# Expert tiles in column groups behind the weighted sums, and a reordered start, in a fused attention and mixture-of-experts layer

**Profiler page.** How to read it: one execution, slowest core, us unless ns; L and a number is a source line. 1 busy time by engine, 2 the same in 40 slices (tenths; PEclk the granted TensorE clock), 3 DMA queues, 4 the chain that set the end, 5 groups by cost and what they waited for, 6 DMA issues and landing times. The chain is left out here.

```text
span 1660.8 us, 39709 instructions
## 1 busy us (share of the span) xinstructions
PE 1514.0 (91%) x15264; PEld 680.9 (41%) x15264; DVE 1035.0 (62%) x2745; ACT 1318.0 (79%) x1694; POOL 499.6 (30%) x477
## 2 busy tenths in 40 slices
PE   5998997899999999998999999989999999878975
PEld 2555554223334443343444333434444333323554
DVE  6888775988864454545545444454455444578697
ACT  4788776888898888887888888878888889888511
POOL 1322331000023333343443333333334334122143
PEclk9999998999999999999999999999999999999988
DMA  6858766343344455454554455454455554487883
GB/s 200 272 195 260 253 209 200 78 115 91 90 147 135 130 149 137 131 149 125 147 135 135 128 141 140 137 136 131 138 134 145 141 137 130 131 232 227 277 277 130
DMA packets 201091, 265.59 MB, mean 160 GB/s; under 512 B 90961, under 2 KB 158593, under 8 KB 200641
## 3 DMA queue, kind: packets, MB, share of 16 engines
q1 hardware_dynamic: 168256, 171.72, 36.9%
q0 software_dynamic: 24192, 82.86, 16.3%
q10 hardware_dynamic: 8448, 8.39, 1.4%
HBM read 180.56 MB, written 90.46 MB: 163 GB/s over the span
## 5 line engine op out<-in xcount | busy, mean ns | idle before, releaser
L1494 ACT ACTIVATE probs_att<-SC_att 128x1024 f32<-128x1024 f32 (+10 forms) x1306 | 1076.0, 911 | 159.6 <-PE SC_att L1377 151.4
L1403 PE MATMUL O_att<-probs_att,V_att 128*32 128x512 f32 (+7 forms) x8144 | 636.9, 409 | 42.4 <-DVE probs_att L1519 26.9
L1519 DVE TENSOR_TENSOR probs_att<-probs_att,decay 128x128 f32<-128x128 f32 x1024 | 265.0, 287 | 263.5 <-ACT probs_att L1494 259.4
L1403 PEld LDWEIGHTS O_att<-probs_att,V_att 128*32 128x32 f32 x8144 | 177.6, 110 | 199.7 <-issue 117.2
L1334 POOL DMA_INDIRECT ys<-ys_att,back_of_att x144 | 148.4, 1030 | 353.4 <-DVE ys_att L1585 263.2
L1377 PE MATMUL SC_att<-Q,K_turned_att 64*128 64x512 f16 (+7 forms) x1244 | 221.7, 310 | 12.5 <-issue 5.2
L1377 PE MATMUL SC_att<-Q,K 64*128 64x512 f16 (+9 forms) x1154 | 200.5, 301 | 7.6 <-DVE K_turned_att L1506 7.2
L1328 POOL DMA_INDIRECT x<-xn,row_of_att x144 | 140.3, 974 | 119.0 <-ACT probs_att L1494 107.3
L1377 PEld LDWEIGHTS SC_att<-Q,K_turned_att 64*128 64x128 f16 x1244 | 67.1, 94 | 261.1 <-ACT probs_att L1494 170.6
L1322 POOL DMA_INDIRECT x<-w_rows,owner x72 | 73.8, 1025 | 333.5 <-DVE row_of_att L1568 217.6
L699 POOL TENSOR_TENSOR inverse<-qk_tok,inverse 128x512 f16<-128x512 f32 x64 | 76.3, 1201 | 172.2 <-ACT inverse L731 165.0
(11 more groups left out here) (205 smaller groups left out, 1683.4 us busy)
## 6 DMA issues: line engine op xcount, KB each, us to landing
K<-k_stack SPq DMA_DIRECT2D x86, 256.0 KB
Q<-q_stack SPq DMA_DIRECT2D x86, 256.0 KB
x<-ys POOLq DMA_DIRECT2D x32, 512.0 KB, 4.8
x<-in_x SPq DMA_DIRECT2D x24, 512.0 KB, 6.7
k_stack<-inverse SPq DMA_DIRECT2D x96, 128.0 KB
q_stack<-inverse SPq DMA_DIRECT2D x96, 128.0 KB
inverse<-k_stack SPq DMA_DIRECT2D x42, 256.0 KB
inverse<-q_stack SPq DMA_DIRECT2D x42, 256.0 KB
```

Of the source, the lines that this page charges most:

```text
L1403: mm = pe.matmul(O[VW * g:VW * (g + 1), col:col + width * len(mine)], V[par][:, k, :], spans[:, j0:j0 + BPB * (len(mine) - 1) + 1:BPB, :], ...
L1494: nc.scalar.activation(probs[home][:, side + chunk.base:side + chunk.base + chunk.width], SC[:, c % SLOTS, start:start + chunk.width], ACT ...
L1519: v.tensor_tensor(diag, diag, decay[:, head_of(chunk.head), :], ALU.mult).then_inc(faded, 1)
```

**Starting point.**

| | before |
|---|---|
| median of three runs | 1658.49 us |
| profiled execution, own time | 1662.57 us |
| its span in the profile | 1660.8 us |
| TensorE matmuls busy | 1514.0 us, 91% |
| ScalarE busy | 1318.0 us, 79% |
| VectorE busy | 1035.0 us, 62% |
| GpSimd busy | 499.6 us, 30% |
| mean granted TensorE clock | 0.977 of full speed |

**Computes.**

```python
xn = layernorm(x)
q, k, v = split_heads(xn @ W_qkv.T + b_qkv)
probs = softmax(q @ k.T / 4 - slope[h] * abs(i - j))
s = (probs @ v) @ W_out.T + b_out

comb = top2_of_8_experts_in_the_better_group(sigmoid(xn @ router.T), correction_bias)
y_e = (silu(xn @ w_gate[e]) * (xn @ w_up[e])) @ w_down[e]
shared = (silu(xn @ sw_gate) * (xn @ sw_up)) @ sw_down
out = x + s * silu(sum_e(comb[e] * y_e) + shared)
```

**Modification.** In the first stage the transposed first block is taken out of PSUM ahead of the rounding of the weights; the rounding of the q, k, v weights is done in three parts, in the order k, q, v, and TensorE waits for each part where it first uses it. A block's normalization is applied one block ahead instead of two. In the second stage the expert blocks are placed in the steps that end with weighted sums, and are issued after those sums instead of ahead of the step's last scores; gate, up and down are split into four matmuls of 32 weight columns each, in the four column groups that the sums use. The turns remain transposes of the whole array.

```diff
@@ first stage, TensorE @@
-                pe.wait_ge(w_high, 2)
-                pe.wait_ge(w_low, 2)
+                weights(1)
                 k_chunks(0)
                 for j in range(NBLK):
+                    if j == 0:
+                        weights(2)
                     q_chunks(j)
...
@@ first stage, ScalarE @@
+                take_xT(0)
                 act.wait_ge(scaled, 1)
-                high(0, w_qkv[:, 0], raw_qkv)
+                for m in (1, 0, 2):
+                    high(0, w_qkv[:, 0, :, m * D:(m + 1) * D], raw_qkv[:, :, m * D:(m + 1) * D])
                 high(1, w_r[:, 0], raw_r)
-                take_xT(0)
                 high(2, w_gu[:, 0, :, :, E, :], raw_gu[:, :, :, E, :])
-                root(1)
                 for j in range(NBLK):
-                    if j + 2 < NBLK:
-                        root(j + 2)
+                    if j + 1 < NBLK:
+                        root(j + 1)
                         warm_up()
...
@@ first stage, VectorE @@
                 scales(0, 3, 0)
-                low_part(0, w_qkv, raw_qkv)
-                low_part(1, w_r, raw_r)
                 take_xT(0)
...
+                for k, m in enumerate((1, 0, 2)):
+                    cols = slice(m * D, (m + 1) * D)
+                    low_part(0, 1 + k, w_qkv[:, 0, :, cols], w_qkv[:, 1, :, cols], raw_qkv[:, :, cols])
...
                 ln_stats(1)
-                ln_apply(1)
...
-                    if j + 2 < NBLK:
-                        ln_apply(j + 2)
+                    if j + 1 < NBLK:
+                        ln_apply(j + 1)
...
@@ second stage, the plan @@
-            ready = next(st.chunks[0] for s, st in enumerate(STEPS) if (len(st.chunks) > 1 or s % 2 == 1) and ...
+            ready = next(st.chunks[0] for s, st in enumerate(STEPS) if (len(st.chunks) > 1 or s % 2 == 0) and ...
@@ second stage, TensorE: gate_up @@
                     for k, (c, wp, xp) in enumerate(PRODUCTS):
-                        mm = pe.matmul(F[:, n * TILE_IN:(n + 1) * TILE_IN], w_of(i, wp, c, n), xT[:, xp, c, :], start=(k == 0), stop=(k == len(PRODUCTS) - 1))
+                        for g in range(BPB):
+                            mine = slice(VW * g, VW * (g + 1))
+                            mm = pe.matmul(F[mine, n * TILE_IN:(n + 1) * TILE_IN], w_of(i, wp, c, n)[:, mine], xT[:, xp, c, :], start=(k == 0),
+                                           stop=(k == len(PRODUCTS) - 1), skip_group_check=True)
@@ down @@
                     for t in range(2):
-                        mm = pe.matmul(F[:, t * D:(t + 1) * D], hid[:, t * P:(t + 1) * P], w[:, i % 3, WGU:WROW],
-                                       start=True, stop=True)
+                        for g in range(BPB):
+                            mm = pe.matmul(F[VW * g:VW * (g + 1), t * D:(t + 1) * D], hid[:, t * P + VW * g:t * P + VW * (g + 1)], w[:, i % 3, WGU:WROW],
+                                           start=True, stop=True, skip_group_check=True)
@@ the order of TensorE's work @@
                 for s in range(NS):
                     for c in STEPS[s].chunks:
                         if c + SLOTS < NC:
                             scores(c + SLOTS)
...
+                    if s % 2 == 0 or len(STEPS[s].chunks) > 1:
+                        for ready in range(summed, s):
+                            weighted_sum(ready)
+                        summed = s
+                    for c in STEPS[s].chunks:
                         for i in ff_due("turn", c):
                             turn_tile(i)
...
                         for i in ff_due("down", c):
                             down(i)
-                    if s % 2 == 0 or len(STEPS[s].chunks) > 1:
-                        for ready in range(summed, s):
-                            weighted_sum(ready)
-                        summed = s
```

More of the change, by code:

```diff
@@ L516, in store_weights @@
                 def store_weights(e):
-                    sp.wait_ge(w_high, 3 + len(PIECES))
-                    sp.wait_ge(w_low, 3 + len(PIECES))
+                    sp.wait_ge(w_high, 5 + len(PIECES))
+                    sp.wait_ge(w_low, 5 + len(PIECES))
                     sp.wait_ge(loaded, ALL_LOADED)
@@ L553, in _ @@
                 load_x(3)
-                store_xn(1)
                 for j in range(NBLK):
@@ L560, in _ @@
                         load_x(j + 4)
-                    if j + 2 < NBLK:
-                        store_xn(j + 2)
+                    if j + 1 < NBLK:
+                        store_xn(j + 1)
                     if j == 0:
@@ L659, in down, with weights @@
                     mm.then_inc(down_mm, 1)
+                def weights(n):
+                    pe.wait_ge(w_high, n)
+                    pe.wait_ge(w_low, n)
                 pe.wait_ge(raw_in, 16 * len(first_loads))
                 turn(0)
-                pe.wait_ge(w_high, 2)
-                pe.wait_ge(w_low, 2)
+                weights(1)
                 k_chunks(0)
                 for j in range(NBLK):
+                    if j == 0:
+                        weights(2)
                     q_chunks(j)
@@ L670, in _ @@
                         gate_up(j)
+                    if j == 0:
+                        weights(3)
                     values(j)
+                    if j == 0:
+                        weights(4)
                     router(j)
@@ L675, in _ @@
                     if j == 0:
-                        pe.wait_ge(w_high, 3)
-                        pe.wait_ge(w_low, 3)
+                        weights(5)
                         pe.wait_ge(loaded, ALL_LOADED)
@@ L850, in scales, with low_part @@
                     last.then_inc(scaled, 1)
-                def low_part(n, w, raw):
-                    dve.wait_ge(w_high, n + 1)
-                    v.scalar_tensor_tensor(out=w[:, 1], in0=raw, scalar=scale[:, n:n + 1], in1=w[:, 0],
+                def low_part(n, order, high, low, raw):
+                    dve.wait_ge(w_high, order)
+                    v.scalar_tensor_tensor(out=low, in0=raw, scalar=scale[:, n:n + 1], in1=high,
                                            op0=ALU.mult, op1=ALU.subtract).then_inc(w_low, 1)
@@ L865, in low_experts @@
                     c, n = PIECES[k]
-                    dve.wait_ge(w_high, 4 + k)
+                    dve.wait_ge(w_high, 6 + k)
                     v.scalar_tensor_tensor(out=w_gu[:, 1, c, n, 0:E, :], in0=raw_gu[:, c, n, 0:E, :], scalar=scale[:, 3:4],
@@ L937, in _ @@
                 scales(0, 3, 0)
-                low_part(0, w_qkv, raw_qkv)
-                low_part(1, w_r, raw_r)
                 take_xT(0)
-                dve.wait_ge(w_high, 3)
-                v.scalar_tensor_tensor(out=w_gu[:, 1, :, :, E, :], in0=raw_gu[:, :, :, E, :], scalar=scale[:, 2:3],
-                                       in1=w_gu[:, 0, :, :, E, :], op0=ALU.mult, op1=ALU.subtract).then_inc(w_low, 1)
+                for k, m in enumerate((1, 0, 2)):
+                    cols = slice(m * D, (m + 1) * D)
+                    low_part(0, 1 + k, w_qkv[:, 0, :, cols], w_qkv[:, 1, :, cols], raw_qkv[:, :, cols])
+                low_part(1, 4, w_r[:, 0], w_r[:, 1], raw_r)
+                low_part(2, 5, w_gu[:, 0, :, :, E, :], w_gu[:, 1, :, :, E, :], raw_gu[:, :, :, E, :])
                 ln_stats(1)
-                ln_apply(1)
                 dve.wait_ge(loaded, ALL_LOADED)
@@ L949, in _ @@
                 dve.wait_ge(biased, 1)
-                ln_stats(2)
                 for j in range(NBLK):
@@ L960, in _ @@
                         product(j, c)
-                    if j + 3 < NBLK:
-                        ln_stats(j + 3)
+                    if j + 2 < NBLK:
+                        ln_stats(j + 2)
                     if j == NBLK - 1:
@@ L1120, in attend_stage @@
             least = ff_first + i * FF_EACH if part == "turn" else 0
-            ready = next(st.chunks[0] for s, st in enumerate(STEPS) if (len(st.chunks) > 1 or s % 2 == 1) and st.chunks[0] >= ready + apart and ENDS[st.chunks[0]] >= least)
+            ready = next(st.chunks[0] for s, st in enumerate(STEPS) if (len(st.chunks) > 1 or s % 2 == 0) and st.chunks[0] >= ready + apart and ENDS[st.chunks[0]] >= least)
             FF_AT[i][part] = ready
```

**Estimate beforehand.** The prediction took TensorE to bound the kernel where the expert blocks lie. From 1658.5 us it subtracted 21 for the second stage and 2 for the first, giving 1635 us, with a range of 1605 to 1662 us.

**After the run.** About level: a run takes 0.39% more time than it did.

The changed kernel took 1666.34 us, the kernel before 1660.59 us (medians of 42 runs of each). The ratio is 1.0039, with a 95% interval of 1.0028 to 1.0051: slower by 0.4%, about 6 us. One run of the changed kernel fell into a slow state, 2047.23 us at a mean granted clock of 0.653, and is left out of the ratio.

The account below looks back on a forecast made before the run.

Parts of the forecast that it names:

- half of the 40 as kept: Second stage: of 40 us saved on TensorE, half counted as kept, 21 us, since ScalarE may starve for scores.
- The saving: Expert blocks on TensorE: 0.23 us for each of 216 blocks, at most 50 us, say 40 with whole-array turns.
- The part for the block's own change of form: Expert blocks joining the sums on TensorE: each gives up about 0.13 us, taken from gate and up.
- The part for joining two batches of scores: Scores around an expert block on TensorE: joining two batches saves another 0.10 us a block.
- The split itself should cost nothing: Gate and up on TensorE: 48 records at 0.027 us each are again 1.29 us, so no added cost.
- 2 to 3 us from the first stage, of which 2 last: First stage: with only the k third of the rounding ahead of TensorE's products, 2 to 3 us gained, 2 lasting.
- The strongest way to be slower: Gate and up: short records cost 0.04 us, adding 45 us against 40 saved; lumps cost ScalarE 15 more; about 1676 us.

**Why the prediction was wrong.**

The forecast was 1635 us, 23 under the kernel before, and the measured change was 0.4% slower.

- **Main cause of the outcome.** The changed place puts a tile's gate product behind a weighted sum, and in steps of two chunks behind one more batch of scores, while ScalarE's tanh of that tile kept its old place, three chunks behind. ScalarE takes its work in order, so it stood still before every tanh: from 550 to 1450 us its waits there were 85.6 us in 67 tiles, where they had been 18.6 us in 31. The changed kernel with VectorE's products and the down product one chunk later took 1662.2 us; with the tanh one chunk later as well, and nothing else different, it took 1628.8. So the old place of the tanh cost the change 33 us, more than the 23 that the forecast had counted on in all. The new places alone, with matmuls of the whole array and the old first stage, took 1684.05 us against 1658.92.
- **The step that failed: "half of the 40 as kept".** Against a saving of 40 us the prediction set that ScalarE starves for scores, because sum and gate product make a block of 2.4 us, and it gave that a flat half. The argument named the right engine and the wrong wait. The starving for scores became less (105.5 to 72.4 us). What grew was the wait ahead of the tanh (18.6 to 85.6 us). Beside this the sum has a slip of 1 us: half of 40 is 20, not the 21 written.
- **The saving: 0.23 us for each of 216 blocks, at most 50 us, put at 40 for the turns.** Blocks that share the form of the sums do save time, but less than was counted. For the same 28 heads and 43 tiles (129 blocks) TensorE's busy time fell by 14.9 us, 0.12 a block or 25 us for all 216. The part for the block's own change of form, 0.13 us, was nearly right: the sums and expert blocks took some 12 us less, 0.09 a block. All of it lies at the gate, up and down blocks, since a sum ahead of a turn takes 1.00 us as before. The part for joining two batches of scores, 0.10 us, was too large: the scores took 3.1 us less, 0.02 a block. With the tanh later the busy time fell by 19.5 us (537.0 to 517.5), 0.15 a block or 33 us in all. Some 1.5 us of the further 4.6 go with a granted clock of 0.997 instead of 0.994; the rest is not explained, and waits too short to show as idle in the changed kernel are one possible reason.
- **"The split itself should cost nothing."** Right. With the split alone the ratio was 1.0003 (0.9984 to 1.0022), and 48 short records take 1.45 us where 12 took 1.42. It gains mainly next to the sums: TensorE's busy time for the 28 heads fell by 8.8 us behind them and by 2.1 at the old places. The Trainium skill, "TensorEngine Tiling (Array Packing)", Key Properties, says that changing the tiling mode drains TensorE, and that different tiles can run in parallel. The trace agrees as far as it can show it: a sum of eight records takes 0.88 us where a block in the same form follows and 1.00 where scores or a turn in another form do.
- **"2 to 3 us from the first stage, of which 2 last."** The mechanism held and the size was low. The first product starts 2.9 us earlier, and with the new first stage alone the kernel took 1653.0 us against 1658.9, 5.9 us less. Where the other 3 us come from was not looked into.
- **The strongest way to be slower.** It was set on short records of 0.04 us each. That did not happen; the way that came about was not among those named.

The wait ahead of the tanh could have been estimated from the profile before. Its page gives the mean of one exponential, 911 ns:

```profile
L1494 ACT ACTIVATE probs_att<-SC_att 128x1024 f32<-128x1024 f32 (+10 forms) x1306 | 1076.0, 911 | 159.6 <-PE SC_att L1377 151.4
```

In a step of two chunks, where 54 of the 72 gate products now lie, ScalarE has two exponentials left ahead of the tanh once it has freed the slot for the step's last scores: 1.8 us. TensorE has 0.3 us of scores, a sum of 1.0 and the product of 1.4 ahead of it: 2.7 us. The difference is 0.9 us for a tile, before any delay between engines; measured were 1.3.

The parts do not add up by themselves. By the ratios the start brings -7 us, the split alone 0, the new places alone +22; the changed kernel stands at +6. So behind the sums the split brings back some 9 us of those 22 (13 by the medians). With the tanh and the down product one chunk later the whole is 30 us under before; with 6 from the start, 24 are left for the second stage.

**What to carry to other kernels.**

When a block of work moves later in one engine's fixed order, move its consumers in the other engines' orders by as much, and work out for each what it has left to do until the block is done. ScalarE, waiting for a side task, held up exponentials whose scores were ready. A shift of that kind has to be tried together with the move: here moving tanh and down product by one chunk brought 37 us with the new places and nothing with the old ones (9.5 us slower, most of it at a lower granted clock). A lower busy time on the engine that bounds a stretch is no gain yet; compare the time between two fixed points of equal work.

**What the runs showed of the hardware that was not expected.**

A form shared with the neighbour is worth something only where the blocks touch: a sum of eight records took 0.88 us ahead of a gate or down block in the same form, and 1.00 ahead of scores or a turn (medians from 550 to 1450 us of the changed kernel). Splitting a matmul of 128 columns into four of 32 was free in both places (gate and up, medians of 1.43 against 1.42 us), although the number of records rose fourfold. For the float32 down product it was even a small gain: 1.06 us as 4 records, 1.00 as 16 at the old place, 0.98 behind the sums.
